# Applying the expert gate to the hidden rows on GpSimd instead of to the projected rows on VectorE

## The chip, the cores and the metric

The kernel runs on one core of one Trainium2 chip. Its time is the device time of one execution in microseconds (us), and the number that counts is the median over several executions. The engines are TensorE (PE in the profile, with PEld for its weight loads), VectorE (DVE), ScalarE (ACT), GpSimd (POOL) and SyncE (SP), which issues the DMAs.

## The reference

An input of 32 sequences of 64 rows and 128 columns (2048 rows) goes through eight residual steps: a cross attention, a six-layer local attention network, a small cross attention, an fp8 linear layer, a second small cross attention, a mixture of experts, a third small cross attention, and a second mixture of experts. The change touches only the two mixtures:

```python
# first mixture: 8 routed experts and a shared one
shared = new_gelu(xf @ Wfc_s + bfc_s) @ Wproj_s + bproj_s
gate = gate.at[arange(N)[:, None], topk_i].add(topk_p)        # N x 8, two non-zero per row
for e in range(8):
    h = new_gelu(xf @ Wfc[e] + bfc[e]) @ Wproj[e] + bproj[e]
    routed = routed + h * gate[:, e:e + 1]
return shared + routed
# second mixture: 8 experts, no shared one
h = gelu(einsum('bsd,edf->ebsf', x, W1) + b1[:, None, None, :], approximate=False)
eo = einsum('ebsf,efd->ebsd', h, W2) + b2[:, None, None, :]
out = einsum('ebsd,bse->bsd', eo, comb)                       # comb: the gates
```

All experts are computed for all rows. The hidden width is 512, the model width 128, all in fp32.

## The kernel before

The 2048 rows are 16 tiles of 128 rows, or four quads of 512 rows. The last part of the program, from about 1730 us on, is one merged stage. It runs 85 slots, numbered by `u`, and each engine has its own list of what it does in a slot (`merged_tensor`, `merged_scalar`, `merged_vector`, `merged_gpsimd`, `merged_sync`). Two kinds of work share the slots.

**Jobs.** From slot 15 on (`LEAD`), each slot holds one job: one expert on one quad. There are 68: four quads with 9 experts (the shared expert, x = 8, comes first in each quad), then four quads with 8. In its slot a job computes four hidden chunks of 128 by 512 on TensorE (L1402), and ScalarE applies the GELU (L1647) into one of two buffers, which the profile calls `turned` and `straight_odd` after the tensors whose room they reuse. In the next slot TensorE multiplies them by the second weights (`output`, L1412), four matmuls into one PSUM bank (`acc`, the first half of `w2`), each job starting the bank anew. Two slots after its own, VectorE's `apply` takes that bank: one instruction adds the bias column and multiplies by the gate (L1815, L1813 for the shared expert), a second adds the result to `m_accT` in SBUF (L1820). `m_accT` and the scratch `m_gated` appear as `kT` and `gate`. The gate of an expert is a row of 512 values, spread over all partitions by a DMA out of DRAM (L1979) into one of six buffers (`m_gateB`, named `b_wqkv`). After the last expert of a quad `tail` turns `m_accT` back with four transposes (L1419), and VectorE adds it to the residual (L1829).

**Works.** A work is one tile of one small cross attention. It begins in slot `u`, and its scores and softmax follow in `u + 1`, its output in `u + 2`. Works stand in every slot from 12 to 39, in 45 to 48, and in 54 to 57. For each work VectorE takes the statistics of the next tile (L598, L600), GpSimd computes the reciprocal root (L611, L613), VectorE normalises into `normed` (L605), scales the attention rows (`rden` L1763, `s_rows` L1766), does the softmax shift (L1754, L1756) and the keys (L1772), adds the attention output to the residual (L1779), takes its statistics, waits for GpSimd's root again and normalises into `y_all` (L605). GpSimd also adds a bias to the residual tile (`biased`, L1952). On TensorE the scaled rows are turned (L1499) and later multiplied by the output weights (L1525).

Every engine executes its own list strictly in order, and semaphores join the lists. In a slot VectorE's list is: `apply` of job u-2, statistics and `normed` of the next work, `s_rows`, softmax shift, keys, residual add, `y_all`. GpSimd's is: `biased`, the root for `normed`, the root for `y_all`. The gate values of a quad are computed in slot 15, 24, 33 or 42 in the first mixture (its first slot, that of the shared expert), and in slot 50, 58, 66 or 74 in the second (the slot before the quad's first). The fp8 layer's quantisation (L1879 to L1888) stands behind `y_all` in slots 6, 10, 22 and 26; TensorE waits for its result (L1567).

The lines of the two engines that exchange the gate work are, before the change, these:

```python
last = dve.scalar_tensor_tensor(out=k.m_accT[:, :] if i == 0 else k.m_gated, in0=out, scalar=bias,
                                in1=k.m_gateB[:, g % SPREAD, :], op0=ALU.add, op1=ALU.mult)
...
last = dve.tensor_tensor(k.m_accT[:, :], k.m_accT[:, :], k.m_gated, ALU.add)
```

Of the kernel before, what the change touches and what calls it, by code (L numbers as in the profile page):

```python
# [38 lines left out]
def build(nc, a, out):  # L39
    ctx = ExitStack()  # L40
    with ctx:
# [122 lines left out]
        k.m_bcol = sb("m_bcol", [P, 9])  # L164
# [25 lines left out]
        k.m3_bcol = sb("m3_bcol", [P, 8])  # L190
        k.m_gated = k.gate[:, 0, :]
# [1188 lines left out]
def merged_tensor(pe, k):  # L1380
# [24 lines left out]
    def output(job, c):  # L1405
        e, q, x, i, J = job
        if c == 0 and i == 0:
            pe.wait_ge(k.acc_added, e * QUADS + q)
        if c == 0 and J:
            pe.wait_ge(k.applied, J)  # L1410
        pe.wait_ge(k.ring_read, RING["hidden", J, c] + 1)
        mm = pe.matmul(acc, k.m_proj[:, x, c, :], k.m_hid[J % 2][:, c, :], start=(c == 0), stop=(c == 3))  # L1412
        if c == 3:
            mm.then_inc(k.out_done, 1)

    def tail(e, q):
        pe.wait_ge(k.acc_summed, e * QUADS + q + 1)
# [329 lines left out]
def merged_vector(dve, k):  # L1747
# [52 lines left out]
    def apply(job):  # L1800
        e, q, x, i, J = job
        out, bias, g = k.w2[:, 0:512], (k.m_bcol, k.m3_bcol)[e][:, x:x + 1], gated_before(J)
        if J == 0:
            dve.wait_ge(k.e2_loaded, 16 * EXPERT2_LOADS)
        if e and J == NE[0] * QUADS:
            dve.wait_ge(k.e3_loaded, 16 * EXPERT3_LOADS)
        if i == 0:
            dve.wait_ge(k.acc_turned, e * QUADS + q)
        if x < 8:
            dve.wait_ge(k.gb_loaded[g % SPREAD], 16 * (g // SPREAD + 1))  # L1810
        dve.wait_ge(k.out_done, J + 1)
        if x == 8:
            last = dve.tensor_scalar(k.m_accT[:, :], out, bias, None, ALU.add)  # L1813
        else:
            last = dve.scalar_tensor_tensor(out=k.m_accT[:, :] if i == 0 else k.m_gated, in0=out, scalar=bias,  # L1815
                                            in1=k.m_gateB[:, g % SPREAD, :], op0=ALU.add, op1=ALU.mult)
        last.then_inc(k.applied, 1)
        dve.wait_ge(k.applied, J + 1)
        if i:
            last = dve.tensor_tensor(k.m_accT[:, :], k.m_accT[:, :], k.m_gated, ALU.add)  # L1820
            if i < NE[e] - 1:
                link(dve, k, last)
            else:
                last.then_inc(k.acc_summed, 1)

# [110 lines left out]
def merged_gpsimd(pool, k):  # L1936
    def root(q):

        pool.wait_ge(k.ring_read, RING["logits", 1, q] + 1)
# [16 lines left out]
    for u in range(SLOTS):  # L1956
        work, before2, after = work_at(u), work_at(u - 2), work_at(u + 1)
# [12 lines left out]
def merged_sync(sp, k, a, gates, out):  # L1970
    rows = out.rearrange("(t p) d -> p t d", p=P)

    def spread(J):

        e, q, x, i, J = job_at(LEAD + J)
        g = gated_before(J)
        if g >= SPREAD:
# [184 lines left out]
def layout(i):  # L2162
# [44 lines left out]
    for m, (fc, bfc, proj, brow) in ((2, layers2), (3, layers3)):  # L2207
# [24 lines left out]
```

## Time and profile before

| | |
|---|---|
| time, median of 3 executions | 2571.23 us (2570.98 to 2574.15) |
| the profiled execution | 2574.15 us, span 2572.4 us |
| PE busy over the span | 2402.7 us, 93% |
| DVE busy | 1905.8 us, 74% |
| ACT busy | 1463.0 us, 57% |
| POOL busy | 1178.8 us, 46% |
| mean granted TensorE clock | 0.975 of 2.4 GHz |

The busy times are sums over stages with different limits. An fp32 matmul of 512 columns leaves two records, so a count of 544 stands for 272 matmuls. In a timeline row the first number is the start in us from the beginning of the span, the second the time it took; what stands in brackets is how long the engine had been idle, and what released it. The last of the three stages, from 1892 us on (slot 15), is the one with jobs in it.

### The profile page before, as it was taken

The numbers are of one execution on the slowest core, as the hardware profiler recorded it, in microseconds if no ns is written. First come the engines' busy times: TensorE is split into PE (matmuls) and PEld (weight loads), VectorE is DVE, ScalarE is ACT, GpSimd is POOL, SyncE is SP. The second block draws the span as 40 slices with busy tenths as digits, with TensorE's granted clock in tenths as the row PEclk, the third lists the DMA queues.
The fourth block names the chain that finished last, engine by engine and source line by source line (L and its number), as shares of the span: only waits on it lengthen the run. The fifth ranks groups of instructions, "written<-read, shape, count | busy, mean of one in ns | idle before, by whom it ended". The sixth has DMA issues, their size and how long they took to land.

```text
span 2572.4 us, 61077 instructions
## 1 busy us (share of the span) xinstructions
PE 2402.7 (93%) x25528; PEld 1452.4 (56%) x25528; DVE 1905.8 (74%) x3472; ACT 1463.0 (57%) x2051; POOL 1178.8 (46%) x867
## 2 busy tenths in 40 slices
PE   6887899999999999999999999977789999999999
PEld 5775566665666666566666566644444455554443
DVE  4765899999899999999999989935666666454322
ACT  2332566666666666666666666623356677665443
POOL 1221777767777777777776767711111111111000
PEclk9998999999999999999999999988899999999999
DMA  3000000100000000000000100002000001021111
GB/s 120 5 5 5 1 2 2 33 4 12 18 18 7 7 26 10 7 7 26 10 13 2 34 2 10 2 1 83 7 31 14 30 16 39 28 64 50 37 38 41
DMA packets 36006, 55.95 MB, mean 22 GB/s; under 512 B 6365, under 2 KB 20710, under 8 KB 35498
## 3 DMA queue, kind: packets, MB, share of 16 engines
q1 hardware_dynamic: 35754, 52.33, 6.6%
q8 instruction: 190, 3.11, 0.5%
q14 instruction: 62, 0.51, 0.1%
HBM read 51.13 MB, written 1.19 MB: 20 GB/s over the span
## 4 chain that ended last, share of the span: by engine, by line
PE 52%; DVE 25%; ACT 11%; issue 9%; POOL 3%; SPq 0%; DMA 0%; DVEq 0%; POOLq 0%; ACTq 0%
PE w L1402 9%; PE w L1412 8%; DVE turned L1056 4%; DVE norm L1063 4%; PE w L765 4%; PE w L790 4%; PE w L778 4%; PE py L803 4%; PE w L519 3%; DVE straight_odd L1051 2%; DVE top L568 2%; PE w L856 2%; ACT sq L1002 2%; PE w L1531 2%; ACT sq L993 2%
## 5 line engine op out<-in xcount | busy, mean ns | idle before, releaser
L593 POOL TENSOR_TENSOR prob<-prob,rden 128x1024 f32<-128x1024 f32 x112 | 213.2, 1904 | 207.5 <-DVE rden L582 207.5
L563 ACT ACTIVATE prob<-logit 128x512 f32<-128x512 f32 x224 | 137.6, 630 | 282.2 <-DVE logit L571 282.2
L1402 PE MATMUL w<-qT,m_fc 128*128 128x512 f32 x544 | 270.3, 609 | 0.0
L1172 POOL TENSOR_TENSOR straight_odd<-straight_odd,turned 128x1024 f32<-128x1024 f32 x96 | 227.3, 2368 | 82.8 <-DVE turned L1056 79.9
L1172 POOL TENSOR_TENSOR straight<-straight,turned 128x1024 f32<-128x1024 f32 x96 | 226.5, 2368 | 45.0 <-DVE turned L1056 45.0
L1056 DVE TENSOR_TENSOR turned<-w,rot 128x512 f32<-128x512 f32 x384 | 245.6, 681 | 0.0
L1166 POOL TENSOR_TENSOR straight_odd<-straight_odd,rnorms 128x1024 f32<-128x1024 f32 x96 | 180.6, 1902 | 116.9 <-DVE rnorms L1077 116.9
L1063 DVE TENSOR_REDUCE norm<-sq 128x16 f32<-128x1024 f32 x192 | 224.3, 1211 | 0.0
L1166 POOL TENSOR_TENSOR straight<-straight,rnorms 128x1024 f32<-128x1024 f32 x96 | 180.5, 1900 | 72.4 <-DVE rnorms L1077 72.4
L611 POOL TENSOR_TENSOR fresh_roots<-fresh_means,eps 128x1 f32<-128x1 f32 x64 | 12.1, 190 | 401.2 <-DVE fresh_means L600 401.2
L765 PE MATMUL w<-b_wqkv,m_proj 128*128 128x512 f32 x384 | 192.8, 625 | 2.8 <-DVE turned L1056 1.5
L790 PE MATMUL w<-b_wqkv,m_proj 128*128 128x512 f32 x384 | 190.9, 620 | 0.0
L1010 ACT COPY qT<-w 128x1024 f32<-128x1024 f32 x96 | 97.3, 1014 | 157.9 <-PE w L815 157.9
L778 PE MATMUL w<-b_wqkv,m_proj 128*64 128x512 f32 x768 | 186.0, 605 | 0.0
L803 PE MATMUL py<-oT,b_wo 128*128 128x256 f32 x768 | 175.4, 382 | 1.1 <-ACT oT L1031 1.1
L803 PEld LDWEIGHTS py<-oT,b_wo 128*128 128x128 f32 x768 | 146.9, 192 | 41.9 <-issue 22.8
L1002 ACT ACTIVATE sq<-w 128x1024 f32<-128x1024 f32 x96 | 98.3, 1024 | 115.1 <-PE w L790 115.1
L1647 ACT ACTIVATE straight_odd<-w,m_bfc 128x512 f32<-128x512 f32 x136 | 93.5, 687 | 115.0 <-PE w L1402 111.9
L519 PE MATMUL w<-probT,v 64*64 64x64 f32 x7168 | 132.4, 223 | 24.7 <-ACT probT L1015 19.6
L519 PEld LDWEIGHTS w<-probT,v 64*64 64x64 f32 x7168 | 117.3, 137 | 62.4 <-ACT probT L1015 36.2
L579 DVE TENSOR_REDUCE den<-prob 128x8 f32<-128x512 f32 x224 | 143.6, 683 | 9.6
L1647 ACT ACTIVATE turned<-w,m_bfc 128x512 f32<-128x512 f32 x136 | 93.5, 688 | 100.8 <-PE w L1402 98.1
(259 smaller groups left out, 5270.0 us busy)
## 6 DMA issues: line engine op xcount, KB each, us to landing
b_wqkv<-gates SPq DMA_DIRECT2D x64, 256.0 KB, 3.7
b_wqkv<-in_b_wqkv SPq DMA_DIRECT2D x18, 512.0 KB, 3.6
ctxT<-in_ctxT SPq DMA_DIRECT2D x64, 64.0 KB, 1.8
b_wo<-in_b_wo SPq DMA_DIRECT2D x6, 512.0 KB, 3.9
m_fc<-in_m_fc SPq DMA_DIRECT2D x1, 2304.0 KB, 9.1
m_proj<-in_m_proj SPq DMA_DIRECT2D x1, 2304.0 KB, 13.0
m_fc<-in_m_fc SPq DMA_DIRECT2D x8, 256.0 KB, 3.5
m_proj<-in_m_proj SPq DMA_DIRECT2D x8, 256.0 KB, 3.8
```

What stands on the lines that cost most here:

```text
L519: mm = pe.matmul(w[64 * c:64 * c + 64, at:at + 64], k.v2[r, s, b, 64 * h:64 * h + 64], k.probT[r, h, 64 * b:64 * b + 64], start=True, stop ...
L593: pool.tensor_tensor(flat, flat, k.rden[:, s, :, None].broadcast_to([P, HEADS, SEQ]), ALU.mult).then_inc(k.prob_ready, 1)
L765: mm = pe.matmul(k.w0[:, 512 * c:512 * c + 512], shifted_rows(k, g % TILES), k.b_wqkv[:, 512 * c:512 * c + 512], start=True, stop=True)
L778: mm = pe.matmul(k.w2[64 * p:64 * p + 64, 512 * b:512 * b + 512], k.z[:, 2 * t + b, :], k.b_wqkv[:, 2048 + 512 * p:2560 + 512 * p], start= ...
L790: mm = pe.matmul(k.w1[:, 512 * c:512 * c + 512], shifted_rows(k, g % TILES), k.b_wqkv[:, 1024 + 512 * c:1536 + 512 * c], start=True, stop= ...
L803: mm = pe.matmul(k.py[:, 0:2 * P], k.b_wo[:, h, :], k.oT[:, h, :, :].rearrange("p a n -> p (a n)"), start=(h == 0), stop=(h == PAIRS - 1))
L1056: last = dve.tensor_tensor(k.turned[:, i, :, to], heads[:, :, of], rot[:, 2 * i + 1, None, to].broadcast_to([P, HEADS, half]), ALU.mult)
L1063: dve.tensor_reduce(k.norm2[:, i, :], k.sq[:, i, :, :], AX.X, ALU.add).then_inc(norm2, 1)
L1166: pool.tensor_tensor(k.straights[s][:, i, :, :], k.straights[s][:, i, :, :], k.rnorms[:, s, i, :, None].broadcast_to([P, HEADS, HD]), ALU. ...
L1172: pool.tensor_tensor(k.straights[s][:, i, :, :], k.straights[s][:, i, :, :], k.turned[:, i, :, :], ALU.add).then_inc(added, 1)
L1402: pe.matmul(claim(("hidden", J, c)), k.m_fc[:, x, c * P:(c + 1) * P], k.m_xT[:, q, :], start=True, stop=True).then_inc(k.ring_full, 1)
L1412: mm = pe.matmul(acc, k.m_proj[:, x, c, :], k.m_hid[J % 2][:, c, :], start=(c == 0), stop=(c == 3))
```

## The change

The sum over experts now stays in PSUM. `output` no longer starts the bank for each job but only for the first of a quad. The gate is multiplied onto the hidden rows before the second matmul, by GpSimd (`scale_hidden`), in two instructions per routed job of 128 by 1024 elements each: half 0 after the GELU of chunk 1, half 1 after that of chunk 3. The shared expert is not scaled. The bias of all experts of a quad is one more matmul at the quad's end, of the gates (9 or 8 rows by 512) with the bias rows. ScalarE copies the finished bank to SBUF for the transposes (`copy_acc`). VectorE's `apply` is gone: 68 instructions of L1813 or L1815, and 60 of L1820. The buffers of the spread gates come free one slot earlier.

```diff
     def output(job, c):
...
-        if c == 0 and J:
-            pe.wait_ge(k.applied, J)
-        pe.wait_ge(k.ring_read, RING["hidden", J, c] + 1)
-        mm = pe.matmul(acc, k.m_proj[:, x, c, :], k.m_hid[J % 2][:, c, :], start=(c == 0), stop=(c == 3))
+        if x == 8:
+            pe.wait_ge(k.ring_read, RING["hidden", J, c] + 1)
+        elif c % 2 == 0:
+            pe.wait_ge(k.h_scaled, 2 * gated_before(J) + c // 2 + 1)
+        mm = pe.matmul(acc, k.m_proj[:, x, c, :], k.m_hid[J % 2][:, c, :], start=(i == 0 and c == 0), stop=False)
         if c == 3:
             mm.then_inc(k.out_done, 1)
+        if c == 3 and i == NE[e] - 1:
+            brow = (k.m_brow, k.m3_brow)[e]
+            pe.matmul(acc, brow[0:NE[e], :], k.m_gateT[0:NE[e], 512 * q:512 * q + 512], start=False,
+                      stop=True).then_inc(k.acc_full, 1)
...
+    def copy_acc(e, q):
+        act.wait_ge(k.acc_full, e * QUADS + q + 1)
+        act.copy(k.m_accT[:, :], k.w2[:, 0:512]).then_inc(k.acc_copied, 1)
...
@@ merged_scalar
+        if u in TAIL_AT:
+            copy_acc(*TAIL_AT[u])
         if job:
             gelu(job, 0)
...
@@ merged_vector
-        if job_at(u - 2):
-            apply(job_at(u - 2))
         if u in PRODUCT_AT:
             add_product(PRODUCT_AT[u])
...
@@ merged_gpsimd
+    def scale_hidden(job, half):
+        e, q, x, i, J = job
+        g = gated_before(J)
+        chunks = slice(2 * half, 2 * half + 2)
+        pool.wait_ge(k.gb_loaded[g % SPREAD], 16 * (g // SPREAD + 1))
+        pool.wait_ge(k.ring_read, RING["hidden", J, 2 * half + 1] + 1)
+        rows = k.m_hid[J % 2][:, chunks, :]
+        pool.tensor_tensor(rows, rows, k.m_gateB[:, g % SPREAD, None, :].broadcast_to([P, 2, 512]),
+                           ALU.mult).then_inc(k.h_scaled, 1)
...
+        gated = job and job[2] < 8
         if after:
             rstd_gpsimd(pool, k, k.norm, PHANTOM + after[2] + TILES, after[2] % 2)
+        if gated:
+            scale_hidden(job, 0)
         if before2:
             rstd_gpsimd(pool, k, k.fresh, PHANTOM + before2[2] + TILES, before2[2] % 2)
+        if gated:
+            scale_hidden(job, 1)
...
@@ merged_sync
-            sp.wait_ge(k.applied, gated[g - SPREAD] + 1)
+            sp.wait_ge(k.h_scaled, 2 * (g - SPREAD + 1))
...
-            free = LEAD + gated[g - SPREAD] + 2 if g >= SPREAD else 0
+            free = LEAD + gated[g - SPREAD] + 1 if g >= SPREAD else 0
```

GpSimd's list in a slot that has a work and a routed job, before the change (the root for `normed`, the root for `y_all`, and the next slot's `biased`):

```order
L611 TENSOR_TENSOR norm_roots<-norm_means,eps 128x1 [waits norm_mv]
L613 TENSOR_TENSOR norm_roots<-norm_roots,power 128x1 [waits norm_eps]
L611 TENSOR_TENSOR fresh_roots<-fresh_means,eps 128x1 [waits fresh_mv]
L613 TENSOR_TENSOR fresh_roots<-fresh_roots,power 128x1 [waits fresh_eps]
L1952 TENSOR_TENSOR x_all<-x_all,s_bo 128x128 [waits norm_normed]
```

The same slot after it, where L1927 is `scale_hidden` and `turned` the hidden rows:

```order
L611 TENSOR_TENSOR norm_roots<-norm_means,eps 128x1 [waits norm_mv]
L613 TENSOR_TENSOR norm_roots<-norm_roots,power 128x1 [waits norm_eps]
L1927 TENSOR_TENSOR turned<-turned,b_wqkv 128x1024 [waits ring_read,gate_spread1]
L611 TENSOR_TENSOR fresh_roots<-fresh_means,eps 128x1 [waits fresh_mv]
L613 TENSOR_TENSOR fresh_roots<-fresh_roots,power 128x1 [waits fresh_eps]
L1927 TENSOR_TENSOR turned<-turned,b_wqkv 128x1024 [waits ring_read,gate_spread1]
L1945 TENSOR_TENSOR x_all<-x_all,s_bo 128x128 [waits norm_normed]
```

A scaling of 128 by 1024 now stands directly behind each of the two roots, and the next `biased` behind the second.

VectorE's list from the `y_all` of one slot to the `s_rows` of the next, before the change:

```order
L605 TENSOR_SCALAR y_all<-x_all,fresh_means,fresh_roots 128x128
L1815 SCALAR_TENSOR_TENSOR gate<-w,m_bcol,b_wqkv 128x512
L1820 TENSOR_TENSOR kT<-kT,gate 128x512
L598 BN_STATS norm_stats<-x_all 128x6
L600 BN_AGGR norm_means<-norm_stats 128x2
L605 TENSOR_SCALAR normed<-x_all,norm_means,norm_roots 128x128
L1763 RECIPROCAL rden<-py 128x16
L1766 TENSOR_TENSOR s_rows<-py,rden 128x128
```

and after it:

```order
L605 TENSOR_SCALAR y_all<-x_all,fresh_means,fresh_roots 128x128
L598 BN_STATS norm_stats<-x_all 128x6
L600 BN_AGGR norm_means<-norm_stats 128x2
L605 TENSOR_SCALAR normed<-x_all,norm_means,norm_roots 128x128
L1774 RECIPROCAL rden<-py 128x16
L1777 TENSOR_TENSOR s_rows<-py,rden 128x128
```

The two instructions of `apply` are gone from between `y_all` and the statistics; nothing else has moved on this engine.

## Rows read from the trace of the kernel before

**Rows 1.** A stretch's length, then busy us of PE, PEld, DVE, ACT, POOL; clock; DMA.

```profile
2090.00:2140.00 50.00, 49.55 (x346) 26.88 (x345) 34.35 (x70) 36.06 (x57) 7.59 (x20) 1.00 0.08 23
```

**Rows 2.** The chain of waits, slots 20 and 21: start, us, what.

```profile
1952.05 0.86 PE w L1402 x2
...
1963.54 0.86 PE w L1402 x2
```

**Rows 3.** Timeline of slot 20 (`straight_odd` is its hidden buffer).

```profile
1953.22 0.29 DVE L598 BATCH_NORM_STATS2 norm_stats<-x_all 128x6 f32<-128x128 f32 x1
...
1953.92 0.69 ACT L1647 ACTIVATE straight_odd<-w,m_bfc 128x512 f32<-128x512 f32 x1
...
1954.81 0.35 DVE L605 TENSOR_SCALAR normed<-x_all,norm_means,norm_roots 128x128 f32<-128x128 f32 x1 [1.00 <-POOL norm_roots L613]
...
1955.35 0.29 DVE L1766 TENSOR_TENSOR s_rows<-py,rden 128x128 f32<-128x128 f32 x1
...
1956.84 0.27 PE L1499 MATMUL pt<-ident,s_rows 128*128 128x128 f32 x1
...
1958.23 0.69 ACT L1647 ACTIVATE straight_odd<-w,m_bfc 128x512 f32<-128x512 f32 x1 [0.25 <-PE w L1402]
...
1960.56 0.38 PE L1525 MATMUL py<-s_w,s_oT 128*128 128x128 f32 x2
...
1960.98 0.29 DVE L1779 TENSOR_TENSOR x_all<-x_all,py 128x128 f32<-128x128 f32 x1 [1.30 <-PE py L1525]
...
1962.23 0.55 POOL L613 TENSOR_TENSOR fresh_roots<-fresh_roots,power 128x1 f32<-128x1 f32 x1
...
1962.75 0.46 POOL L1952 TENSOR_TENSOR x_all<-x_all,s_bo 128x128 f32<-128x128 f32 x1
1962.82 0.47 DVE L605 TENSOR_SCALAR y_all<-x_all,fresh_means,fresh_roots 128x128 f32<-128x128 f32 x1 [0.93 <-POOL fresh_roots L613]
1963.21 0.74 DVE L1815 SCALAR_TENSOR_TENSOR gate<-w,m_bcol,b_wqkv 128x512 f32<-128x512 f32 x1
```

**Rows 4.** Line 605 over the whole run: ns min/median/max, first and last start.

```profile
L605 DVE TENSOR_SCALAR y_all<-x_all,fresh_means,fresh_roots x64: 345/469/475, 61.1 to 2395.0; 128x128 f32<-128x128 f32 x52, - x12
```

**Rows 5.** Line 1066 over the whole run, then the timeline at 267 us.

```profile
L1066 DVE TENSOR_SCALAR norm<-norm x96: 181/181/1130, 262.0 to 1665.9; 128x32 f32<-128x32 f32 x96
...
267.22 4.66 POOL L1172 TENSOR_TENSOR straight_odd<-straight_odd,turned 128x1024 f32<-128x1024 f32 x2
...
270.79 1.13 DVE L1066 TENSOR_SCALAR norm<-norm 128x32 f32<-128x32 f32 x1
```

**Rows 6.** GpSimd's sums and products of 128 by 1024, whole run.

```profile
L1172 POOL TENSOR_TENSOR straight<-straight,turned x96: 2357/2367/2385, 257.4 to 1645.9; 128x1024 f32<-128x1024 f32 x96
...
L1166 POOL TENSOR_TENSOR straight<-straight,rnorms x96: 1895/1901/1903, 263.5 to 1653.1; 128x1024 f32<-128x1024 f32 x96
```

**Rows 7.** Timeline of slot 22's end: TensorE waits for the quantisation.

```profile
1990.43 0.61 PE L1567 MATMUL w<-ident,xnT 128*128 128x128 bf16 x4 [3.92 <-DVE xnT L1886]
```

**Rows 8.** Timeline of slot 66: TensorE's turn of the gates.

```profile
2446.71 0.60 PE L1450 MATMUL w<-ident,m_gate 128*8 128x128 f32 x4
```

**Rows 9.** Groups of lines from 1700 us on: a matmul with 86 rows.

```profile
L897 PE MATMUL py<-hid,c_w 86*128 86x512 f32 x4 | 2.0, 592 | 0.0
```

**Rows 10.** Timeline of the end of the program.

```profile
2562.88 3.70 PE L1412 MATMUL w<-straight_odd,m_proj 128*128 128x512 f32 x8 [0.94 <-DVE gate L1815]
...
2566.71 0.75 DVE L1815 SCALAR_TENSOR_TENSOR gate<-w,m_bcol,b_wqkv 128x512 f32<-128x512 f32 x1 [3.17 <-PE w L1412]
2567.50 0.69 DVE L1820 TENSOR_TENSOR kT<-kT,gate 128x512 f32<-128x512 f32 x1
```

**Rows 11.** The page's DMA issues: KB, median us to landing.

```profile
b_wqkv<-gates SPq DMA_DIRECT2D x64, 256.0 KB, 3.7
```

**Rows 12.** Stretches around TensorE's waits in slot 15.

```profile
1897.00:1905.00 8.00, 5.01 (x30) 2.98 (x29) 7.32 (x20) 6.83 (x11) 1.16 (x3) 0.89 0.03 9
1905.00:1912.00 7.00, 7.00 (x54) 3.25 (x52) 3.16 (x7) 3.37 (x7) 0.74 (x2) 0.88 0.42 129
```

More of the change, by code:

```diff
@@ L163, in build @@
         k.m_bfc = sb("m_bfc", [P, 9, 4])
-        k.m_bcol = sb("m_bcol", [P, 9])
+        k.m_brow = sb("m_brow", [9, P])
         k.m_wr = sb("m_wr", [P, 8])
@@ L189, in build @@
         k.m3_bfc = sb("m3_bfc", [P, 8, 4])
-        k.m3_bcol = sb("m3_bcol", [P, 8])
-        k.m_gated = k.gate[:, 0, :]
+        k.m3_brow = sb("m3_brow", [8, P])
         k.m_gateB = k.b_wqkv[:, :].rearrange("p (g n) -> p g n", n=512)
@@ L331, in build @@
         k.ring_read = sem("ring_read")
-        k.applied = sem("gate_applied")
+        k.h_scaled = sem("hidden_scaled")
         k.out_done = sem("experts_out")
-        k.acc_summed = sem("acc_summed")
+        k.acc_full = sem("acc_full")
+        k.acc_copied = sem("acc_copied")
         k.acc_turned = sem("acc_turned")
@@ L1408, in output @@
             pe.wait_ge(k.acc_added, e * QUADS + q)
-        if c == 0 and J:
-            pe.wait_ge(k.applied, J)
-        pe.wait_ge(k.ring_read, RING["hidden", J, c] + 1)
-        mm = pe.matmul(acc, k.m_proj[:, x, c, :], k.m_hid[J % 2][:, c, :], start=(c == 0), stop=(c == 3))
+        if x == 8:
[3 more added lines that the diff above has]
+        mm = pe.matmul(acc, k.m_proj[:, x, c, :], k.m_hid[J % 2][:, c, :], start=(i == 0 and c == 0), stop=False)
         if c == 3:
             mm.then_inc(k.out_done, 1)
+        if c == 3 and i == NE[e] - 1:
+            brow = (k.m_brow, k.m3_brow)[e]
+            pe.matmul(acc, brow[0:NE[e], :], k.m_gateT[0:NE[e], 512 * q:512 * q + 512], start=False,
+                      stop=True).then_inc(k.acc_full, 1)
     def tail(e, q):
-        pe.wait_ge(k.acc_summed, e * QUADS + q + 1)
+        pe.wait_ge(k.acc_copied, e * QUADS + q + 1)
         for j in range(4):
@@ L1798, in normalise @@
                          k.normed[:, W % 2, :]).then_inc(k.norm.normed, 1)
[L1800 to L1824, printed above, removed]
     def tail(e, q):
@@ L1956, in merged_gpsimd @@
     for u in range(SLOTS):
-        work, before2, after = work_at(u), work_at(u - 2), work_at(u + 1)
+        work, before2, after, job = work_at(u), work_at(u - 2), work_at(u + 1), job_at(u)
         if work:
@@ L2060, in load_experts @@
     for dst, src in ((k.m_fc[:, :, :], a["m2_fc"]), (k.m_proj[:, :, :, :], a["m2_proj"]), (k.m_bfc[:, :, :], a["m2_bfc"]),
-                     (k.m_bcol[:, :], a["m2_bcol"]), (k.m_wr[:, :], a["m2_wr"])):
+                     (k.m_brow[:, :], a["m2_brow"]), (k.m_wr[:, :], a["m2_wr"])):
         sp.dma_start(dst, src).then_inc(k.e2_loaded, 16)
-    for dst, src in ((k.m3_bfc[:, :, :], a["m3_bfc"]), (k.m3_bcol[:, :], a["m3_bcol"]), (k.m_wp[:, :], a["m3_wp"]),
+    for dst, src in ((k.m3_bfc[:, :, :], a["m3_bfc"]), (k.m3_brow[:, :], a["m3_brow"]), (k.m_wp[:, :], a["m3_wp"]),
                      (k.m_sim[:, :], a["m3_sim"]), (k.m_temp[:, :], a["m3_temp"].partition_broadcast(P))):
@@ L2210, in layout @@
         a[f"m{m}_proj"] = proj.reshape(-1, 4, P, P).transpose(2, 0, 1, 3)
-        a[f"m{m}_bcol"] = brow.T
+        a[f"m{m}_brow"] = brow
     a["m2_wr"] = n["L2_ffn_Wr"]
```

## The prediction, written before the result was known

> **What bounds the kernel now.** The page's busy shares come first (in the table above): TensorE 93%, VectorE 74%, GpSimd 46%. They mix stages, so I took the busy time by stretch in the stage that the change touches, from 1892 us on. From 2090 to 2140 us, where slots hold a work and a job, TensorE is busy 49.55 of 50 us, VectorE 34.35, GpSimd only 7.59, and the clock is full [rows 1]. The chain of waits says the same: through slot 20 it holds nothing but TensorE, and the slot takes 1963.54 - 1952.05 = 11.49 us [rows 2]. So what VectorE is relieved of is not on the path. The 0.74 and 0.69 us of `apply` per job end nothing there, and the question is whether the new work on GpSimd comes between two links that TensorE waits for.
>
> TensorE's waits on VectorE in a slot run over GpSimd twice. In the timeline [rows 3], GpSimd's root ends at 1962.78 and VectorE's `y_all` starts at 1962.82; the other root releases `normed` at 1954.81, and then come `rden`, `s_rows` and TensorE's turn of `s_rows` at 1956.84. `s_rows` ends at 1955.64, so that path has 1.20 us to spare.
>
> **What GpSimd does to VectorE.** The trace shows that a VectorE instruction from SBUF to SBUF stands still while GpSimd works. `y_all` takes 345 ns at least, but 469 in the median [rows 4]. In the row of slot 20, `biased` starts on GpSimd at 1962.75, just ahead of `y_all`, and ends at 1963.21; `y_all` ends at 1963.29, 0.08 later [rows 3]. The plainest case is at 270.79: a tensor_scalar of 128 by 32, 181 ns otherwise, takes 1130 and ends at 271.92, while GpSimd's sum ends at 271.88 [rows 5]. So I count a tensor_scalar that starts after a GpSimd instruction as held to that one's end.
>
> The scaling takes the very place of `biased`: GpSimd's next instruction behind each root starts about 0.03 us before the root's end as recorded, VectorE's normalisation 0.07 us after that. Its data is there: the GELU of chunk 1 ends at 1954.61, before `normed` starts; that of chunk 3 at 1958.92, well before the second [rows 3]. It takes 2.37 us as a sum of two full operands, or 1.90 as a product with an operand that is repeated along the innermost axis [rows 6]. The gate is repeated along the middle axis only, with 512 different values innermost, so I take 2.37.
>
> **The cost of a slot with a work and a scaling.** Half 1 of the job starts at 1962.75 and ends at 1965.12. `y_all` is released there, and the statistics start at 1965.12 instead of 1963.21. (They would have started there without `apply`; before, at 1964.71, that is 1953.22 + 11.49.) From statistics to `normed` it is 1954.81 - 1953.22 = 1.59 us, so `normed` comes at 1966.71. Half 0 of the next job has started 0.07 before it, at 1966.64, and holds it to 1969.01. `s_rows` follows 0.54 us after `normed`'s start when that takes 0.35, so 0.27 after its release: 1969.28 to 1969.57. TensorE turns it at about 1969.63. Its own time for this was 1956.84 + 11.49 = 1968.33: it waits 1.30 us. In the next slot everything repeats from there, since `y_all` itself hangs on TensorE's output (L1525) by way of the residual add. The closed loop, start to start, is: `s_rows` 0.35, TensorE from turn to L1525 3.72, to the add 0.42, to `y_all` 1.84, held 2.30, to `normed` 1.59, held 2.30, to `s_rows` 0.28; in all 12.80 us against TensorE's 11.49 [rows 2, 3]. I take 1.31 us for a slot.
>
> Which slots: both the scaling of the slot before and its own must stand in the way, so both jobs must be routed, a further work must follow, and `s_rows` must be in it. Slots 24 and 33 scale nothing, and in 16, 25 and 34 half 0 comes late, since the gates are only just spread (3.7 us for a DMA to land [rows 11], behind a store of its own). That leaves 17 to 22, 26, 28 to 32 and 35 to 38: 16 slots, 16 x 1.31 = 21.0 us. In the two groups of four works later on the three works in flight never overlap in the way needed.
>
> Slots 23 and 27 follow a quantisation. TensorE waits 3.92 us for it [rows 7], and it begins with `y_all`, which is late by 2.30 - 0.39 = 1.91 us (0.39 is from `y_all`'s start to the next in [rows 3]). 2 x 1.91 = 3.8 us.
>
> The ranking of the gates in slots 50, 66 and 74 runs on VectorE beside a scaling, and TensorE waits for its end (L1450 at 2446.71 [rows 8]). At least nothing: the ranking is mostly tensor_tensor, and no row shows one of those held. At most, in slots 66 and 74, both scalings (4.74 us from about 2442.5) and VectorE's 3.0 us stand one after the other, to 2450.2, so 3.5 us each, and 1 us in slot 50: 8 us. No row decides; I take the middle, 4.
>
> The Trainium skill, in SBUF — State Buffer, Who interferes with whom, says that GpSimd and VectorE share a pair of ports, that whoever comes first has it for the whole instruction, and that besides the two-port forms a VectorE instruction with both inputs in SBUF also contends with a GpSimd one that reads SBUF. The held tensor_scalar agrees; for the ranking the rule gives the upper end, and the sum below would be 4 us higher.
>
> **The other parts.** The bias matmul has few rows but 512 columns. A matmul with 86 rows takes the same 592 ns a record as one with 128 [rows 9], so I price it as a hidden one, 0.86 us [rows 2]; there are eight, on the path. Seven cost 6.0 us. The eighth, with ScalarE's copy behind it (no longer, I take it, than a GELU of the same size, 0.69 [rows 3]), takes the place of the last `apply` (0.75 + 0.69 [rows 10]): nil. The wait of the last job for `apply`, 0.94 us [rows 10], goes. Below, the bias matmul could cost nothing, above no more than that. In the slots without a work a slot is eight matmuls, 6.9 us, and the scalings take 4.7 of it on an idle GpSimd, ready over 3 us before they are used; VectorE is nearly idle there. The spread gates are needed a slot earlier and their buffers come free a slot earlier; in the tightest place, slots 67 and 75, half 0 ends some 2.8 us before its matmul. SyncE's wait on the scaling is over before its turn. ScalarE's copy delays one GELU per quad, inside slots of 7 us and more.
>
> **The sum.** 21.0 + 3.8 + 4.0 + 6.0 - 0.9 = 33.9 us. On the profiled execution, 2574.15, that is 2608.1; this one was the slowest of three, 2.9 above their median, so from 2571.23 I forecast 2605 us, 1.3% slower.
>
> **The rivals.**
> - *A faster scaling.* If its repeated operand is cheap, at 1.90 us, the loop is 11.86 and a slot costs 0.37: 5.9 + 2.9 + 2 + 5.1 = 15.9 with the other parts, so 2587 us. For it: the product rows. Against: its operand has 512 values.
> - *Nothing is held.* The one long case could be chance, and `y_all`'s 469 ns something else. Then only 6.0 - 0.9 = 5.1 us are left, 2576 us, at the edge of 0.2%. Against it: VectorE's end after end lies 0.04 to 0.08 us behind GpSimd's.
> - *Stalls that lower the clock.* After 8 us in slot 15 in which TensorE was busy for 5.01 the next 7 us had 0.88 of the clock [rows 12], 0.84 us lost. In 18 stalled slots that is 15 us more: 2620 us. Against it: the new waits are 1.3 us in 12.8.
> - *Faster.* If the bias matmul with its 9 rows is nearly free and VectorE, rid of 1.43 us ahead of the statistics, lets `normed` through before half 0's data is there, the wait on `apply` goes and each of the 3.92 us waits for the quantisation shrinks by the up to 2 us that VectorE might save ahead of it: 5 us at most, 2566 us. It decides if `y_all` ends no later than before, at 1963.29. Against it stands the order: `y_all` is behind half 1.
>
> **How the numbers follow.** My forecast 0.60, the faster scaling 0.12, nothing held 0.14, the lowered clock 0.10, faster 0.04. The range goes from 2584 (the faster scaling without the gates' part) to 2622 (the clock, or `biased` winning again over the waiting `y_all` at 0.43 more per slot with the gates at 8: 2616). Below it remain nothing held and faster. A difference of 0.2%, 5 us, is about what a measurement of this kernel can tell. Slower by more than that: 0.60 + 0.12 + 0.10 = 0.82; within it 0.14; faster 0.04.
>
> **What would show it.** In the profile after, `y_all` and `normed` take over 2 us in most of slots 17 to 38, and end 0.1 us behind an instruction of `scale_hidden`; TensorE waits before its turn of `s_rows`, about 1.3 us each time, and the slots there take 12.8 us; the slots without a work still take 6.9. TensorE's wait before L1567's successor grows from 3.9 to 5.8. If `scale_hidden` shows 1.90 us, the first rival is right; if `normed` stays at 0.35, the second. I am wrong altogether if slots keep 11.49 us, or if slots without a work grow, since then the path would run through GpSimd itself.

## The result, and the profile after

The changed kernel takes 2612.28 us in the median of four runs (2608.36 to 2614.43), against 2571.23 before. It is slower by 41 us; the ratio on record is 1.0155, 95% interval 1.0138 to 1.0173, and the ratio of these two medians, 1.0160, lies inside it. The prediction said 2605 us, between 2584 and 2622.

The page of the profile after, whose execution took 2607.74 us:

```profile
span 2606.0 us, 61086 instructions
PE 2411.4 (93%) x25544; PEld 1449.5 (56%) x25544; DVE 1916.2 (74%) x3344; ACT 1468.5 (56%) x2059; POOL 1477.3 (57%) x995
L1927 POOL TENSOR_TENSOR turned<-turned,b_wqkv 128x1024 f32<-128x1024 f32 x64 | 149.8, 2351 | 80.3 <-DMA b_wqkv<-gates 40.2
L1927 POOL TENSOR_TENSOR straight_odd<-straight_odd,b_wqkv 128x1024 f32<-128x1024 f32 x64 | 150.5, 2363 | 44.5 <-ACT straight_odd L1652 35.2
```

GpSimd's 128 scalings (L1927; `b_wqkv` is the memory of the spread gates) take 300 us, 2.35 us each. TensorE's busy share is what it was. What cost the time stands in TensorE's waits from 1888 us on (in all, times, longest):

```profile
PE pt L1504 <- DVE s_rows L1777: 16.4, 16, 1.0
PE w L1572 <- DVE xnT L1871: 11.6, 2, 5.8
PE w L1455 <- DVE m_gate L1847: 7.2, 4, 2.9
```

The first did not exist before. The second was 2 x 3.92 [rows 7]. The third, the ranking's, was 1.5 us in all. The timeline around slot 20 answers to [rows 3]:

```profile
1948.92 2.35 POOL L1927 TENSOR_TENSOR turned<-turned,b_wqkv 128x1024 f32<-128x1024 f32 x1
1948.99 2.37 DVE L605 TENSOR_SCALAR y_all<-x_all,fresh_means,fresh_roots 128x128 f32<-128x128 f32 x1 [0.93 <-POOL fresh_roots L613]
1951.24 0.45 POOL L1945 TENSOR_TENSOR x_all<-x_all,s_bo 128x128 f32<-128x128 f32 x1
1951.28 0.28 DVE L598 BATCH_NORM_STATS2 norm_stats<-x_all 128x6 f32<-128x128 f32 x1
...
1952.71 2.34 POOL L1927 TENSOR_TENSOR straight_odd<-straight_odd,b_wqkv 128x1024 f32<-128x1024 f32 x1
1952.85 2.28 DVE L605 TENSOR_SCALAR normed<-x_all,norm_means,norm_roots 128x128 f32<-128x128 f32 x1 [1.01 <-POOL norm_roots L613]
...
1955.33 0.29 DVE L1777 TENSOR_TENSOR s_rows<-py,rden 128x128 f32<-128x128 f32 x1
...
1955.68 0.33 PE L1504 MATMUL pt<-ident,s_rows 128*128 128x128 f32 x1 [1.02 <-DVE s_rows L1777]
...
1961.72 2.36 DVE L605 TENSOR_SCALAR y_all<-x_all,fresh_means,fresh_roots 128x128 f32<-128x128 f32 x1 [0.94 <-POOL fresh_roots L613]
```

Both normalisations start 0.07 and 0.14 us behind a scaling and end just behind it. `y_all` comes every 12.73 us (1948.99 to 1961.72), where it came every 11.49.

**Where the 40 us are.** ScalarE's fourth GELU of each job follows TensorE's fourth hidden matmul and is in every trace, so the difference of its start between two kernels, from one slot to the next, tells what each slot costs. For slots 66 and 67, before and then after:

```profile
2443.47 0.69 ACT L1647 ACTIVATE straight_odd<-w,m_bfc 128x512 f32<-128x512 f32 x1 [0.17 <-PE w L1402]
...
2450.78 0.69 ACT L1647 ACTIVATE turned<-w,m_bfc 128x512 f32<-128x512 f32 x1 [0.17 <-PE w L1402]
```

```profile
2466.75 0.69 ACT L1652 ACTIVATE straight_odd<-w,m_bfc 128x512 f32<-128x512 f32 x1 [0.17 <-PE w L1402]
...
2478.79 0.69 ACT L1652 ACTIVATE turned<-w,m_bfc 128x512 f32<-128x512 f32 x1 [0.17 <-PE w L1402]
```

The differences are 23.28 and 28.01, so 4.73 us arose between. All 68 jobs of the profiled executions, summed by cause:

| slots | us, after less before | predicted |
|---|---|---|
| 17-22, 26, 28-32, 35-38, each 1.24 to 1.27 | 20.0 | 21.0 |
| 23 and 27, behind a quantisation | 2.24 + 1.98 = 4.2 | 3.8 |
| 51, 67, 75, behind a ranking | 0.97 + 4.73 + 4.61 = 10.3 | 4.0 |
| 25, 34, 43, 52, 60, 68, 76, behind a bias matmul | 0.57 + 0.58 + 1.14 + 1.07 + 0.81 + 1.07 + 1.07 = 6.3 | 6.0 |
| all other slots | under 0.02 each | 0 |
| last GELU to the last store: 11.12 before (its store starts at 2569.66), 9.97 after (2603.26) | -1.1 | -0.9 |
| sum | 39.7 | 33.9 |

The spans differ by only 33.6 us, since the profiled execution of the changed kernel reached slot 15 6.1 us early, in code that the change leaves alone. The granted clock from 200 to 400 us was 0.95 in it against 0.92, and 0.89 against 0.87 from 1600 to 1888. So spans alone would confirm the predicted sum to 0.3 us by accident; the medians, 41 us apart, go with the table.

### The profile page after: what moved, and what is told of

It reads as the page before. It is cut to its first block, busy times and chain, and to the rows that moved or that the text cites. A ratio compares the mean times of both kernels' runs of the same rounds, so it can differ in the third digit from the quotient of the medians.

```text
span 2606.0 us, 61086 instructions
## 1 busy us (share of the span) xinstructions
PE 2411.4 (93%) x25544; PEld 1449.5 (56%) x25544; DVE 1916.2 (74%) x3344; ACT 1468.5 (56%) x2059; POOL 1477.3 (57%) x995
## 4 chain that ended last, share of the span: by engine, by line
PE 47%; DVE 27%; issue 11%; ACT 11%; POOL 4%; SPq 0%; DMA 0%; DVEq 0%; POOLq 0%; ACTq 0%
PE w L1402 7%; PE w L1413 7%; DVE turned L1056 4%; DVE norm L1063 4%; PE w L765 4%; PE w L790 4%; PE w L778 4%; PE py L803 4%; PE w L519 3%; DVE straight_odd L1051 2%; DVE top L568 2%; PE w L856 2%; DVE y_all L605 2%; ACT sq L1002 2%; ACT sq L993 2%
## 5 line engine op out<-in xcount | busy, mean ns | idle before, releaser
L1927 POOL TENSOR_TENSOR turned<-turned,b_wqkv 128x1024 f32<-128x1024 f32 x64 | 149.8, 2351 | 80.3 <-DMA b_wqkv<-gates 40.2
L1927 POOL TENSOR_TENSOR straight_odd<-straight_odd,b_wqkv 128x1024 f32<-128x1024 f32 x64 | 150.5, 2363 | 44.5 <-ACT straight_odd L1652 35.2
```

Source lines behind the costliest of these rows:

```text
L1927: pool.tensor_tensor(rows, rows, k.m_gateB[:, g % SPREAD, None, :].broadcast_to([P, 2, 512]), ALU.mult).then_inc(k.h_scaled, 1)
```

## Experiments

Times are medians, beside about 2571 us for the kernel before on the same chips (2570.7, 2571.3 and 2571.9 in the three groups of runs). Steps by slot are counted as above.

**e1: no scaling.** `scale_hidden` is not called, so the gates are missing from the result, and TensorE waits for the GELUs alone:

```diff
-        if x == 8:
-            pe.wait_ge(k.ring_read, RING["hidden", J, c] + 1)
-        elif c % 2 == 0:
-            pe.wait_ge(k.h_scaled, 2 * gated_before(J) + c // 2 + 1)
+        pe.wait_ge(k.ring_read, RING["hidden", J, c] + 1)
...
-            scale_hidden(job, 0)
...
-            scale_hidden(job, 1)
```

> The changed kernel without GpSimd's scaling of the hidden values (so the gates are left out of the result); the bias matmul, the accumulation in PSUM and ScalarE's copy stay. Holding theory (all that the scaling costs, it costs by holding VectorE instructions): the 16 slots go back from 12.74 to 11.49 us, TensorE's wait for the quantisation from 5.81 to 3.9, the ranking slots lose their 10.3 us; 2612.3 - 20.1 - 4.2 - 10.3 = 2577.7 us. Rival (the new accumulation order and the bias matmul cost the time, the holds are beside it): above 2600 us, and slots stay above 12 us.

Measured: 2576.65 us, ratio 1.0023 (1.0013 to 1.0034). TensorE waits 3.9 us for each quantisation, no longer for `s_rows`, and slots 17 to 22 step by 0.01 or less. So 35.6 of the 41 us hang on the scaling. It also shows what VectorE's relief is worth while TensorE is the bound: `apply` is gone here too, and yet slots 17 to 22 take what they took before. Only slots 16, 23 and 27 are shorter, by 0.48, 0.44 and 0.35 us.

**e2, e7: one hold at a time.** In e2 half 0 waits for `normed`; in e7 half 1 waits for `y_all`:

```diff
 e2
+            if after:
+                pool.wait_ge(k.norm.normed, PHANTOM + after[2] + TILES + 1)
             scale_hidden(job, 0)
 e7
+            if before2:
+                pool.wait_ge(k.fresh.normed, PHANTOM + before2[2] + TILES + 1)
             scale_hidden(job, 1)
```

> The changed kernel, where GpSimd's scaling of half 0 also waits until VectorE's normed is written; the order on GpSimd is the same, and half 1 still holds y_all. Holding theory with a closed loop: normed takes 0.35 us again, the loop is 12.74 - 1.93 = 10.8 us and so below TensorE's 11.49; one hold costs nothing, and all of the 20.1 us of the 16 slots come back, while the waits for the quantisation (5.8 us) and the ranking stay: 2592 us. Rival 1 (each hold costs by itself): half comes back, 2602 us. Rival 2 (GpSimd's own list, with roots behind scalings, sets the time): half 0 starts 0.35 us later, 2612 to 2618 us.

> The mirror image of the kernel in which half 0 waits for normed: here half 0 is as in the changed kernel and half 1 waits until VectorE's y_all is written. Closed loop: either hold alone leaves the loop at 10.8 us, under TensorE's 11.49, so again all 20.1 us of the 16 slots come back. The waits for the quantisation stay near 5.8 us, since half 1 now holds the quantisation's own tensor_scalar and tensor_tensor in place of y_all; the ranking stays: 2592 us. Rival 1 (each hold costs by itself): 2602 us. Rival 2 (half 1 behind y_all delays the next root by more than the path has to spare): 2595 to 2612 us.

Measured: e2 2591.04 us, as expected: all 16 steps are within 0.01, though `y_all` still takes 2.37 us in them. In these slots one hold alone costs nothing. But e7 took 2611.36 us, nothing gained, with waits of 1.2 us before the turn of `s_rows`. Its timeline around slot 21:

```profile
1966.47 2.35 POOL L1927 TENSOR_TENSOR straight_odd<-straight_odd,b_wqkv 128x1024 f32<-128x1024 f32 x1 [0.46 <-DVE y_all L605]
...
1968.78 0.45 POOL L1945 TENSOR_TENSOR x_all<-x_all,s_bo 128x128 f32<-128x128 f32 x1
1969.20 0.18 POOL L611 TENSOR_TENSOR norm_roots<-norm_means,eps 128x1 f32<-128x1 f32 x1
...
1970.12 2.28 DVE L605 TENSOR_SCALAR normed<-x_all,norm_means,norm_roots 128x128 f32<-128x128 f32 x1 [3.24 <-POOL norm_roots L613]
...
1972.94 0.33 PE L1504 MATMUL pt<-ident,s_rows 128*128 128x128 f32 x1 [1.23 <-DVE s_rows L1777]
...
1978.98 0.35 DVE L605 TENSOR_SCALAR y_all<-x_all,fresh_means,fresh_roots 128x128 f32<-128x128 f32 x1 [0.93 <-POOL fresh_roots L613]
1979.24 0.29 DVE L598 BATCH_NORM_STATS2 norm_stats<-x_all 128x6 f32<-128x128 f32 x1
1979.40 2.35 POOL L1927 TENSOR_TENSOR turned<-turned,b_wqkv 128x1024 f32<-128x1024 f32 x1 [0.46 <-DVE y_all L605]
...
1979.63 0.18 DVE L600 BATCH_NORM_AGGREGATE norm_means<-norm_stats 128x2 f32<-128x6 f32 x1
```

`y_all` takes 0.35 us again, and the statistics run beside the scaling unhindered. But the next root stands behind half 1 and `biased` on GpSimd and comes no earlier: `normed` waits 3.24 us for it. The step is 1.46 us. My second rival for e7 was right: at this place GpSimd's own list costs as much as the hold.

**e5: GpSimd always second.** Half 0 behind `normed`, half 1 behind `y_all`, and in the ranking slots both behind the gates, in slots 22 and 26 half 1 behind the quantised values:

```diff
+            if u in QUANTISE_AT:
+                pool.wait_ge(k.f.quantised, QUANTISE_AT[u] + 1)
+            if u in GATES_AT:
+                pool.wait_ge(k.gate_ready, GATES_AT[u][0] * QUADS + GATES_AT[u][1] + 1)
+                scale_hidden(job, 0)
```

> The changed kernel, where GpSimd always lets VectorE go first: half 0 waits for normed, half 1 for y_all, both halves for the gates in the ranking slots, half 1 for the quantised values in slots 22 and 26. Holding theory: nothing is held that TensorE waits for, so the time is that of the kernel without the scaling (2576.7 us measured), the bias matmuls being what is left: 2577 us, waits for the quantisation 3.9 us, no wait before the turn of s_rows. Rival (the later half 1 delays the root of the next statistics, behind it on GpSimd, and with it normed and s_rows, which have 1.2 us to spare): some tenths to 1 us in each of 16 slots, 2580 to 2593 us.

Measured: 2577.23 us, ratio 1.0017 (1.0008 to 1.0026). That is e1's time, with the scaling done. The late root does exist (in slot 20 `normed` waits 3.23 us for it), but with `normed` at 0.34 the loop stays under 11.49.

**e3: ranking first.** Only the ranking slots' part of e5.

> The changed kernel, where in the ranking slots (50, 58, 66, 74) both halves are scaled only when VectorE has written the gates. Holding theory, for instructions with two inputs in SBUF as well: the ranking takes as long as in the kernel before, TensorE's waits of 2.9 us in slots 66 and 74 and of 1.0 in slot 50 shrink to 0.6 or less, and with them goes the stretch at 0.70 of the clock behind each; 2612.3 - 10.3 = 2602 us. Rival 1 (the lower clock there has another cause, as the gates' transfers): only the waits come back, about 6 us, 2606. Rival 2 (the scaling that is now later comes too late for the output matmuls of the next slot): 2612 us or more.

Measured: 2600.04 us, 12.2 less than the changed kernel. The steps of slots 51, 67 and 75 are 0.01, 0.01 and 0.00. So the lower clock behind the waits went with the waits, though the gates' transfers are still there. What it takes away is seen in slot 66 of the changed kernel:

```profile
2465.77 0.42 DVE L1832 TENSOR_TENSOR sq<-m_logit 128x256 f32<-128x256 f32 x1
2465.86 5.02 POOL L1927 TENSOR_TENSOR straight_odd<-straight_odd,b_wqkv 128x1024 f32<-128x1024 f32 x2 [1.03 <-ACT straight_odd L1652]
...
2466.11 2.58 DVE L1834 TENSOR_TENSOR sq<-m_logit 128x256 f32<-128x256 f32 x1
...
2468.72 2.45 DVE L1836 TENSOR_TENSOR sq<-sq,m_tri 128x256 f32<-128x256 f32 x1
...
2473.01 0.60 PE L1455 MATMUL w<-ident,m_gate 128*8 128x128 f32 x4 [2.87 <-DVE m_gate L1847]
2473.45 5.30 PE L1402 MATMUL w<-qT,m_fc 128*128 128x512 f32 x8
```

```profile
2473.40:2479.00 5.60, 5.60 (x11) 2.34 (x10) 0.00 (x0) 2.85 (x5) 0.07 (x1) 0.70 0.34 105
```

Two tensor_tensor of 0.42 us are held to 2.58 and 2.45. TensorE waits until 2473.01, 3.0 us later than the step of 23.28 would have had it (2446.71 [rows 8] + 23.28 = 2469.99). The other 1.7 us come after: eight hidden matmuls take 5.30 in place of 3.60 us, at 0.70 of the clock. The same waits are not followed by a lower clock every time. In e7 the wait in slot 66 was 2.86 us, the clock behind it 1.00 and the step 3.01; in e10, which keeps both scalings there, 2.71 us, 1.00 and 2.86; in e8, in slot 74, 2.75 us, 1.00 and 2.90, where the changed kernel has 4.60. So the ranking slots come to 10.3 us in the trace of the changed kernel, and to 8.2 to 8.6 in those three.

**e4: quarters.** Four instructions of 512 elements in place of two of 1024, at the same places.

```diff
             scale_hidden(job, 0)
+            scale_hidden(job, 1)
...
-            scale_hidden(job, 1)
+            scale_hidden(job, 2)
+            scale_hidden(job, 3)
```

> The changed kernel with the scaling in four instructions of 512 elements in place of two of 1024, two in each of the same places. If a VectorE instruction that is held gets in at the border between two GpSimd instructions, each hold is 1.2 us shorter, the loop is about 12.74 - 2.4 = 10.4 us, slots take 11.49, the waits for the quantisation are 4.6 and the ranking is held some 2 us less per slot: 2612.3 - 20.1 - 2.4 - 5 = 2585 us. Rival (VectorE is held as long as GpSimd has work in its list): as the changed kernel or a little more, 2612 to 2614 us, y_all and normed still over 2 us.

Measured: 2585.84 us. The steps in the 16 slots are 0.02 to 0.05.

```profile
1945.77 2.50 POOL L1926 TENSOR_TENSOR turned<-turned,b_wqkv 128x512 f32<-128x512 f32 x2
1945.84 1.28 DVE L605 TENSOR_SCALAR y_all<-x_all,fresh_means,fresh_roots 128x128 f32<-128x128 f32 x1 [0.93 <-POOL fresh_roots L613]
```

`y_all` ends at the border between two GpSimd instructions, not at the end of GpSimd's work. The total met its forecast, 2585, by luck, with parts that did not: the quantisation waits were 5.1, not 4.6 us, slot 23 stepped by 3.76 us, and the ranking slots gave back 2.6 us (10.3 less 7.7), not 5.

**e8, e6: the bias matmul.** e8 is the changed kernel without it. e6 is e5 with bf16 copies of gates and biases as its operands, made by ScalarE three slots after the gates:

```diff
 e6
-            pe.matmul(acc, brow[0:NE[e], :], k.m_gateT[0:NE[e], 512 * q:512 * q + 512], start=False,
+            pe.wait_ge(k.gate16_ready, e * QUADS + q + 1)
+            pe.matmul(acc, k.brow16[e][0:NE[e], :], k.gate16[q % 2][0:NE[e], :], start=False,
```

> The changed kernel without the bias matmul (the experts' output biases are left out of the result); scaling, copy and tails as they are. If the matmul costs what its 512 columns cost, 0.86 us, on TensorE's path: 2612.3 - 8 x 0.86 = 2605.4 us. If the steps at the ends of the quads (0.57, 0.58, 1.14, 1.07, 0.81, 1.07 and 1.07 us in the traces) are due to the copy and the turn behind it, nothing comes back: 2612 us.

> As the kernel in which GpSimd lets VectorE go first, and the bias matmul reads bf16 copies of the gates and the biases, which ScalarE makes three slots after the gates. If a bias matmul costs its 512 columns in the four passes of float32, 0.8 to 1.07 us, and a bf16 one a fourth of that, eight of them give back 5 us: 2572 us, no slower than the kernel before (2571). Rival (the cost at the end of a quad is ScalarE's copy or the order of the accumulation, not the matmul's passes): as without bf16, 2577 us.

Measured: e8 2605.06 us, 7.2 less. e6 2572.01 us, ratio 0.9999 (0.9990 to 1.0009), no difference from the kernel before. The matmul in the changed kernel, one whole one, and in e6 two of the eight:

```profile
2337.63 1.12 PE L1418 MATMUL w<-v,m_brow 9*128 9x512 f32 x2
```

```profile
L1421 PE MATMUL w<-gate16a,brow x2: 385/385/385, 2016.9 to 2231.9; 9*128 9x512 bf16 x2
```

Against e8 the bias matmul cost 0.6 us in slots 24 and 33, where attention work stands beside it, 0.9 in slot 42, and 1.25 us in slots 51, 59, 67 and 75: 7.0 us for seven. Against the kernel before, e8's slots 52, 60, 68 and 76 are shorter by 0.17, 0.44, 0.17 and 0.17 us and slot 43 is longer by 0.25; I put the 0.7 us down to the missing `apply` at the ends of quads, which no run singles out.

**e9: an idle twin, in the kernel before.** All of before, `apply` too, with a product of 128 by 1024 on a tile of its own in the scaling's places. It waits for the same GELUs, and nobody reads its result:

```diff
+        if gated:
+            idle_twin(job, 0)
...
+        if gated:
+            idle_twin(job, 1)
```

> The kernel before, with all its VectorE work, to which GpSimd gets an idle twin of the scaling: a product of 128x1024 on a tile of its own that nobody reads, in the same two places and released by the same GELUs. Holding theory: the twin's result goes nowhere, yet normed and y_all are held 1.9 to 2.3 us. And VectorE's apply, 1.42 us between y_all and the next statistics, now stands in the loop: 12.74 + 1.42 = 14.16 us a slot, 2.67 in each of 16 slots = 42.7; with 4.2 for the quantisations and 10 for the rankings, 2571 + 57 = 2628 us. That would also say what taking VectorE's work away is worth once the loop binds (23 us) and that it is worth nothing before. If apply can shift beside the hold, 2605 us. Rival (it is the handing over of data to TensorE by GpSimd that costs, not the hold): 2571 to 2575 us.

Measured: 2653.23 us. The rival falls: no handing over is needed. Turns of `s_rows` in slots 18 and 19:

```profile
1937.89 0.33 PE L1501 MATMUL pt<-ident,s_rows 128*128 128x128 f32 x1 [2.54 <-DVE s_rows L1768]
...
1952.13 0.33 PE L1501 MATMUL pt<-ident,s_rows 128*128 128x128 f32 x1 [2.54 <-DVE s_rows L1768]
```

The loop is 14.24 us, where 12.74 + 1.42 = 14.16 was expected. Yet the total is 25 us over my figure. TensorE's longer waits cost clock as well: 1962 to 1976 ran at 0.88, and the 16 steps, of 2.0 to 4.2 us, come to 50.4 us in place of 42.7. And `apply`'s own sum, which has both inputs in SBUF, is held too: in slot 59 to 2.83 us, and at the end of that quad to 2.26 us, where TensorE waits 3.80 us for it:

```profile
1962.00:1976.00 14.00, 11.47 (x48) 5.50 (x40) 9.51 (x12) 7.41 (x11) 5.84 (x6) 0.88 0.02 6
```

```profile
2451.17 2.34 POOL L1960 TENSOR_TENSOR spare<-spare,ident 128x1024 f32<-128x1024 f32 x1 [0.72 <-ACT turned L1649]
2451.23 2.83 DVE L1822 TENSOR_TENSOR kT<-kT,gate 128x512 f32<-128x512 f32 x1
...
2461.35 4.83 POOL L1960 TENSOR_TENSOR spare<-spare,ident 128x1024 f32<-128x1024 f32 x2
...
2464.48 2.26 DVE L1822 TENSOR_TENSOR kT<-kT,gate 128x512 f32<-128x512 f32 x1
2466.79 1.12 PE L1421 MATMUL w<-ident,kT 128*128 128x128 f32 x4 [3.80 <-DVE kT L1822]
```

So removing `apply` is worth about 1.5 us a slot, but only in a kernel whose slots hang on VectorE.

**e10: the gate innermost.** The same product, walked so that the gate repeats along the innermost axis:

```diff
-        rows = k.m_hid[J % 2][:, chunks, :]
-        pool.tensor_tensor(rows, rows, k.m_gateB[:, g % SPREAD, None, :].broadcast_to([P, 2, 512]),
+        rows = k.m_hid[J % 2][:, chunks, :].rearrange("p c n -> p n c")
+        pool.tensor_tensor(rows, rows, k.m_gateB[:, g % SPREAD, :, None].broadcast_to([P, 512, 2]),
```

> The changed kernel with the same product walked the other way round, so that the gate is repeated along the innermost axis (2 times, the hidden values at a stride of 512 elements). If a repeated innermost operand is what makes 1.90 us of 2.37, the loop is 12.74 - 0.94 = 11.80, a slot costs 0.31 in place of 1.25 us, and with a little from the quantisations and the rankings it is 2594 us. Rival (the row of 1.90 us is fast because its operand changes only every 64 elements, or strides cost more): 2.37 us or longer, 2612 us or above; each tenth of a us longer adds 0.2 in 16 slots, 3.2 us.

Measured: 2605.12 us. A scaling takes 2.28 us:

```profile
L1927 POOL TENSOR_TENSOR turned<-turned,b_wqkv 128x1024 f32<-128x1024 f32 x64 | 145.0, 2277 | 82.6 <-ACT turned L1652 42.9
```

Neither 1.90 nor 2.37, so both expectations missed. The step is 1.10 in place of 1.25 us, two holds shorter by 0.07 each; that is 2.4 of the 7.2 us. The traces differ by 2.8 us in all: slot 67 steps by 2.86 in place of 4.73, slot 23 by 4.29 in place of 2.24, behind waits of nearly the same length. The other 4 us between the medians are not traced. What makes the products of [rows 6] take 1.90 us was not settled.

**e11, e12: towards a faster kernel.** With the holds gone, the longest waits left are the 2 x 3.8 us for the quantised values. Both versions move TensorE's turn of them, and their product, into the next slot, 23 and 27; e11 on top of e6, e12 in the kernel before:

```diff
+LATE_AT = {u: q for u, q in PRODUCT_AT.items() if u > LEAD}
...
                 hidden(job, 2)
+            if u in LATE_AT:
+                turn_quantised(LATE_AT[u])
...
                 hidden(job, 3)
+            if u in LATE_AT:
+                product(LATE_AT[u])
```

VectorE's `add_product` and the statistics behind it move behind `keys` of that slot.

> The kernel with the bf16 bias matmul in which GpSimd lets VectorE go first, and besides TensorE turns the quantised values inside the slot behind the quantisation (23, 27), after chunk 2 of the hidden values, with the product behind chunk 3, instead of standing at the end of slots 22 and 26 for 3.8 us. Expected from the waits left: 2 x 3.8 of the wait and 2 x 0.7 ahead of the product go, and with them the stretches of low clock behind them (0.5 to 1.7 us each): 2572 - 9 to 12 = 2561 us, faster than both kernels. Rival (VectorE's sum of the product and the statistics come late in slot 23 and TensorE waits at the start of slot 24 instead): 2566 to 2574 us.

> The same shift of the quantised values alone, in the kernel before. If VectorE's relief (no apply) matters for it, this is slower than the other by the 1.4 us of apply per slot that now may stand in the way of the late sum, 2563 to 2568 us; if TensorE alone sets the time, both give the same, 2561 us.

Measured: e11 2567.50 us, ratio 0.9988 (0.9979 to 0.9997); e12 2561.39 us, ratio 0.9961 (0.9948 to 0.9975), the only kernel here clearly faster than the kernel before, by 0.4%; e11's 0.1% lies only just outside its interval. e12 met the figure it was given for the case that TensorE alone sets the time, 2561 us. e11 missed the same figure, and I had expected it to be at least as fast. Of the 7.6 us by which the steps of the two traces differ, 5.6 stand in slots 24, 25, 28 and 29, and 1.5 are e11's bf16 bias matmuls. Slot 28, 4.1 us longer than in the kernel before in e11 and 1.2 in e12, looks like this in e11:

```profile
2053.03 2.34 POOL L1964 TENSOR_TENSOR turned<-turned,b_wqkv 128x1024 f32<-128x1024 f32 x1 [0.46 <-DVE y_all L608]
...
2055.33 0.45 POOL L1982 TENSOR_TENSOR x_all<-x_all,s_bo 128x128 f32<-128x128 f32 x1
2055.74 0.19 POOL L614 TENSOR_TENSOR norm_roots<-norm_means,eps 128x1 f32<-128x1 f32 x1
...
2056.66 0.35 DVE L608 TENSOR_SCALAR normed<-x_all,norm_means,norm_roots 128x128 f32<-128x128 f32 x1 [3.23 <-POOL norm_roots L616]
...
2057.55 0.33 PE L1513 MATMUL pt<-ident,s_rows 128*128 128x128 f32 x1 [2.79 <-DVE s_rows L1809]
```

The mean for that root is there at 2053.43; half 1 and `biased` come first. Behind the wait of 2.79 us the clock was 0.72 (2058 to 2064), which is in the 4.1 as well. Once the path runs over VectorE and the roots, the scaling costs more as a neighbour in GpSimd's list than `apply` costs VectorE: the same turn waits 0.70 us in e12.

## Why the prediction was right, and where it was not

**The loop.** Right. 12.74 us against 12.80, in the 16 slots that were named and no others. The two holds took 0.1 us less than priced: a scaling takes 2.35, not 2.37 us, and `normed` starts 0.14, not 0.07, behind it. TensorE took 0.06 more from the turn of `s_rows` to L1525's successor. TensorE waits 1.03 rather than 1.30 us for `s_rows`; the other 0.2 of a step are TensorE's own busy time, 11.71 us a slot (46.84 in four slots, in the stretch shown below) in place of 11.49. e2 shows that the loop is closed (one hold is free), e9 that the hold needs no data passed on.

What the prediction left out is that half 1 stands in the loop twice, as the holder of `y_all` and as the neighbour ahead of `biased` and the next root. The sum did not change by it, but a remedy does: e7 undid the hold and gained nothing.

**Quantisation.** Right in the wait: 5.81 us against 5.8. The steps, 4.2 against 3.8, are those of one trace and partly luck: in e8, with the same waits, the two slots came to 2.33 + 3.88 = 6.2.

**Ranking.** This is the step that failed: 10.3 us, not 4, and above its own upper end of 8 (8.2 to 8.6 in the traces of e7, e8 and e10). "No row shows one of those held", the prediction said of tensor_tensor, and took the middle. They are held, two of them in each of slots 66 and 74. The Trainium skill's rule in SBUF — State Buffer, Who interferes with whom, that a VectorE instruction with both inputs in SBUF contends with a GpSimd one that reads SBUF, agrees with 2.58 us for 0.42; weighting it more would have given 8. The wait itself, 3.0 us a slot, stayed within the 3.5 allowed. What went beyond is the lower clock behind the wait: 1.7 us in each of slots 66 and 74 here, in only one of the two in the other three traces. Only the third rival had such a loss, and at another place.

**Bias matmul and end.** Right in size: 6.3 against 6.0, and -1.1 against -0.9. But the price of one was too low, and two things made up for it: a full one took 1.12 us, not 0.86, and seven of them 7.0 us against e8; part of it is hidden in slots with attention work, and 0.7 us come back at the ends of quads beside it, as e8 shows.

**The rest.** Slots without a work kept 6.87 us; the late groups of four works never stalled; nothing arose from the gates' earlier transfers. Those parts were priced at nothing and cost under 0.02 us a slot.

**The rivals.** *A faster scaling* and *nothing is held* are refuted by 2.35 us and by e9. *Stalls that lower the clock* was wrong where it was put, in the 16 slots:

```profile
1930.20:1981.15 50.95, 46.84 (x320) 23.67 (x321) 39.23 (x49) 34.46 (x52) 26.10 (x28) 1.00 0.04 11
```

Waits of 1.03 us left it at full speed over four slots; behind the rankings it was right. *Faster* failed at the point it named, `y_all` ending later.

The forecast was 7 us short of the median, and the ranking alone is 6.3 us by the traces.

## What to carry to other kernels

GpSimd being idle says nothing about whether it is free: before giving it a long instruction, look which VectorE instruction is released by the same event, whether it has two inputs in SBUF or is a tensor_scalar from SBUF to SBUF, and which short GpSimd links stand behind. Let the long instruction wait for VectorE's short one, or cut it so that others get in between (35 and 26 of 41 us came back). Relieving an engine off the path gained next to nothing here, 1.1 us at the end of the program and under 0.5 us in a few slots, and one may compare spans only after checking that the untouched stages took the same time.

## What was not expected of the hardware

- A held tensor_scalar of 128x128 ends 0.09 us behind GpSimd (1951.27 to 1951.36), less than the 0.345 us it takes alone. A held tensor_tensor of 128x256 ends 0.29 us behind (2470.88 to 2471.17 in slot 66), of 0.42 alone, and one of 128x512 0.55 us behind (2453.51 to 2454.06 in e9), of 0.69.
- It goes the other way as well: with its start inside VectorE's work, a scaling took 2.67 us in place of 2.35 behind the quantisation of e6, and a tensor_scalar of 128x4, 0.22 us otherwise, took 2.31 us beside it:

```profile
1989.31 0.68 DVE L1885 TENSOR_TENSOR x_all<-x_all,f_bias 128x512 f32<-128x512 f32 x1
...
1989.52 2.67 POOL L1940 TENSOR_TENSOR straight_odd<-straight_odd,b_wqkv 128x1024 f32<-128x1024 f32 x1 [4.63 <-DVE xnT L1884]
1989.91 2.31 DVE L1886 TENSOR_SCALAR f_scale<-f_scale,f_ws 128x4 f32<-128x4 f32 x1
```

- The same wait of TensorE may or may not be followed by a lower clock: 2.86 and 2.87 us in slot 66 of e7 and of the changed kernel gave 1.00 and 0.70, a difference of 1.7 us that no instruction explains. The cause stays open.
